# TensorE's instruction queue in the attention stage: one staging counter, fewer waits, wait values by one addition

## What was changed

GpSimd's three counters (maxima keys, score keys, value rows) become one, `s_stage`, which counts all copies in the order in which GpSimd makes them: six an iteration. Where a unit has no next unit to work ahead for, a copy counts twice, so that the number stays. TensorE waits 12 times an iteration in place of 20: the scores of quarters 0 and 2 share one wait on ScalarE and one on GpSimd, and those of quarters 1 and 3 share the first wait with the values ahead of them. Most wait values are made from the one before by one addition (`snap`), put between an earlier wait and the matmuls, where `settle` stood. In a block of maxima the two halves of the rows (`hh`) now alternate from one matmul to the next; before, both matmuls of one half came first. The loop's end stands behind a quarter's values; before, it stood ahead of them. At a unit's start and end some scores wait for a later exponential than before, and there the values, the transposes of the maxima and the maxima come in another order.

```diff
--- before.py
+++ after.py
@@ -799,8 +799,8 @@
-        (s_sc, s_pr, s_pv, s_mx, s_mr, s_km, s_ks, s_vs) = (sem(n) for n in [
-            "s_sc", "s_pr", "s_pv", "s_mx", "s_mr", "s_km", "s_ks", "s_vs"])
+        (s_sc, s_pr, s_pv, s_mx, s_mr, s_stage) = (sem(n) for n in [
+            "s_sc", "s_pr", "s_pv", "s_mx", "s_mr", "s_stage"])
@@ -817,8 +817,9 @@
             def __init__(self, eng):
                 self.eng = eng
                 self.reg_e, self.reg_k = eng.alloc_register("entries"), eng.alloc_register("key_blocks")
-                eng.reg_mov(self.reg_e, 0)
-                eng.reg_mov(self.reg_k, 0)
+                self.reg_z = eng.alloc_register("staged")
+                for reg in (self.reg_e, self.reg_k, self.reg_z):
+                    eng.reg_mov(reg, 0)
 
             def batch(self, b):
                 self.b = b
@@ -828,15 +829,18 @@
             def unit(self, U):
                 self.e = self.eng.snap(self.reg_e)
                 self.k = self.eng.snap(self.reg_k)
+                self.z = self.eng.snap(self.reg_z)
                 self.pr = self.eng.snap(self.k * 8 + (U * 4 + PRIME))
                 self.pv = self.eng.snap(self.k * 2 + PRIME)
 
             def lead_done(self):
                 self.eng.reg_add(self.reg_e, self.reg_e, self.n * 4 + 8)
+                self.eng.reg_add(self.reg_z, self.reg_z, self.n * 2 + 2)
 
             def unit_done(self, ahead, ahead2):
                 self.eng.reg_add(self.reg_e, self.reg_e, self.n * 4 + (4 if ahead2 else 0) if ahead else 2)
                 self.eng.reg_add(self.reg_k, self.reg_k, self.n)
+                self.eng.reg_add(self.reg_z, self.reg_z, self.n * 6)
 
         def schedule(eng, count, lead, unit):
             def one(T, g, ahead, ahead2):
@@ -999,26 +1003,16 @@
                                   start=False, stop=(w >= NW - 2), skip_group_check=True)
                 last.then_inc(s_mx, 1)
 
-            def maxima_keys(e, staged, m, slot):
-
-                if m % 2 == 0:
-                    pe.wait_ge(s_km, staged * 2 + (PRIME + m // 2 + 1))
-                pe.wait_ge(s_mr, e + (PRIME - 1))
-                settle(pe)
-
-            def maxima_half(g, m, slot, hh):
+            def maxima(g, m, slot, entries=1):
+
                 j = m // 2
                 for i in range(2):
                     sub = 2 * (m % 2) + i
-                    last = mm(ps_m[:, slot, hh, ITER * i:ITER * i + ITER],
-                              qm[half(hh), g, j, 128 * sub:128 * sub + 128], km[half(hh), j, :],
-                              start=True, stop=True)
-                return last
-
-            def maxima_block(g, e, staged, m, slot):
-                maxima_keys(e, staged, m, slot)
-                maxima_half(g, m, slot, 1)
-                maxima_half(g, m, slot, 0).then_inc(s_mx, 1)
+                    for hh in range(2):
+                        last = mm(ps_m[:, slot, hh, ITER * i:ITER * i + ITER],
+                                  qm[half(hh), g, j, 128 * sub:128 * sub + 128], km[half(hh), j, :],
+                                  start=True, stop=True)
+                last.then_inc(s_mx, entries)
 
             def turn_maxima(U, free):
 
@@ -1059,18 +1053,26 @@
                 local_scores(g, 0)
 
             def lead(b):
-                n, e, k = count.n, count.e, count.k
+                n, e, z = count.n, count.e, count.z
                 T = b * NQ
                 for j in range(2):
                     maxima_windows(T, 0, e, j)
                 with pe.Fori(0, n) as it:
                     for m in range(4):
-                        maxima_block(0, e + (it * 4 + (2 + m)), k + it, m, m % 2)
+                        if m % 2 == 0:
+                            pe.wait_ge(s_stage, z + it * 2 + (PRIME + m // 2 + 1))
+                        pe.wait_ge(s_mr, e + (it * 4 + (PRIME + 1 + m)))
+                        settle(pe)
+                        maxima(0, m, m % 2)
                 for j in range(2):
                     maxima_windows(T, 1, e + (n * 4 + 2), j)
                 turn_maxima(T * G, count.pr)
                 for m in range(4):
-                    maxima_block(1, e + (n * 4 + (4 + m)), k + n, m, m % 2)
+                    if m % 2 == 0:
+                        pe.wait_ge(s_stage, z + n * 2 + (PRIME + m // 2 + 1))
+                    pe.wait_ge(s_mr, e + (n * 4 + (PRIME + 3 + m)))
+                    settle(pe)
+                    maxima(1, m, m % 2)
                 local_first(T, 0, T * G, count.pr)
 
             def turn_sums():
@@ -1093,7 +1095,7 @@
-                n, e, k, pr, pv = count.n, count.e, count.k, count.pr, count.pv
+                n, e, z, pr = count.n, count.e, count.z, count.pr
@@ -1108,32 +1110,12 @@
                                       skip_group_check=True)
                     last.then_inc(s_pvl, 1)
 
-                def score(it, p, hh, banks, freed):
-
+                def score(p, hh, banks=None):
                     c, jj = p // 2, p % 2
-                    if jj == 0 and hh == 0:
-                        pe.wait_ge(s_ks, (k + it) * 2 + (PRIME + c + 1))
-                    pe.wait_ge(s_pr, pr + it * 8 + freed)
-                    settle(pe)
-                    mm(ps_s[:, banks[hh], :], ks[half(hh), c, jj, :], qe[half(hh), g, jj, :],
+                    mm(ps_s[:, (banks or PAIR_BANKS)[p][hh], :], ks[half(hh), c, jj, :], qe[half(hh), g, jj, :],
                        start=True, stop=True).then_inc(s_sc, 1)
 
-                FREED = [(3, 3), (4, 5), (7, 7), (8, 9)]
-
-                def quarter(it, p, more, banks=None, freed=None, entries=1):
-                    banks, freed = banks or PAIR_BANKS[p], freed or FREED[p]
-                    for hh in range(2):
-                        score(it, p, hh, banks, freed[hh])
-                    if more:
-                        maxima_keys(*more[1:])
-                        maxima_half(more[0], more[3], more[4], 0)
-                        maxima_half(more[0], more[3], more[4], 1).then_inc(s_mx, entries)
-
-                def values(it, c, part, end=False):
-                    if part == 0:
-                        pe.wait_ge(s_vs, (k + it) * 2 + (PRIME + c + 1))
-                        pe.wait_ge(s_pr, pr + it * 8 + (4 * c + 8))
-                        settle(pe)
+                def values(c, part, end=False):
                     n0 = Q // 2 * part
                     for h in range(HG):
                         last = mm(ps_o[32 * h:32 * h + VW, n0:n0 + Q // 2], vs[:, c, VW * h:VW * h + VW],
@@ -1141,88 +1123,151 @@
                     if part == 1:
                         last.then_inc(s_pv, 1)
 
-                def block_of(at, m, entry, slot=None):
-
-                    return (1 - g, e + entry, k + n + at, m, m % 2 if slot is None else slot) if ahead else None
-
-                def first_body():
-                    local_values()
-                    quarter(0, 2, block_of(1, 2, 2))
-                    values(0, 0, 0)
-                    quarter(0, 3, block_of(1, 3, 3))
-                    pe.wait_ge(s_mr, ex + (PRIME - 1))
-                    settle(pe)
-                    turn_sums()
-                    values(0, 0, 1)
-                    quarter(1, 0, block_of(2, 0, 5, 1))
-                    values(0, 1, 0)
-                    quarter(1, 1, block_of(2, 1, 6, 0), entries=2 - g)
-                    if g == 0:
-                        pe.wait_ge(s_on, PRIME + U + 1)
-                        pe.wait_ge(s_mr, ex + (PRIME + (2 if ahead else 1)))
-                        settle(pe)
-                        turn_outputs()
+                def both(p, more, windows, freed, staged, entry, following):
+
+                    pe.wait_ge(s_pr, freed)
+                    staged = pe.snap(staged)
+                    pe.wait_ge(s_stage, staged)
+                    entry = pe.snap(entry)
+                    for hh in range(2):
+                        score(p, hh)
+                    if more:
+                        pe.wait_ge(s_mr, entry)
+                        following = pe.snap(following)
+                        maxima(*more)
                     else:
-                        pe.wait_ge(s_onc, PRIME + T + 1)
-                        pe.wait_ge(s_mr, ex + (PRIME + (2 if ahead else 0)))
-                        settle(pe)
-                        projection()
-
-                def body(it):
-                    values(it - 1, 1, 1)
-                    quarter(it, 2, block_of(it + 1, 2, it * 4 + 4))
-                    values(it, 0, 0)
-                    if g == 0:
-                        pe.wait_ge(s_onc, PRIME + T + 1)
-                    quarter(it, 3, block_of(it + 1, 3, it * 4 + 5))
-                    values(it, 0, 1)
-                    quarter(it + 1, 0, block_of(it + 2, 0, it * 4 + 6))
-                    values(it, 1, 0)
-                    quarter(it + 1, 1, block_of(it + 2, 1, it * 4 + 7))
+                        following = pe.snap(following)
```

(192 more changed lines are left out.)

## What the kernel has to compute

```python
qkv = (x @ w_qkv).reshape(B, N, 3, H, hd).transpose(2, 0, 3, 1, 4)
q, k, v = (qkv[0], qkv[1], qkv[2])
...
local = jnp.abs(pos[None, :] - pos[:, None]) < LOCAL_WINDOW
mask = jnp.where(local[None, :, :] | high_info[:, None, :], 0.0, NEG_INF)
attn = jnp.einsum('bhid,bhjd->bhij', q, k) * scale + mask[:, None, :, :]
attn = jax.nn.softmax(attn, axis=-1)
out = jnp.einsum('bhij,bhjd->bhid', attn, v)
```

## Baseline

| | before |
|---|---|
| time, median of 3 | 7835.03 us (7829.08 to 7843.42) |
| profiled execution: its own time, span | 7838.36 us, 7836.1 us |
| TensorE matmul / VectorE / ScalarE / GpSimd busy | 77% / 63% / 55% / 32% |
| granted TensorE clock, mean of the span | 0.841 |

### One profiled run, no edit

One profiled execution on the slowest core, in us unless ns is written; L12 is line 12 of the kernel. 1 busy time (PEld: TensorE's weight loads), 2 busy tenths in 40 slices (PEclk: granted clock), 3 DMA queues, 4 the chain that ended last, 5 costly groups with the idle time before them and its releaser, 6 DMA issues. The chain is left out here.

```text
span 7836.1 us, 227725 instructions
## 1 busy us (share of the span) xinstructions
PE 6070.9 (77%) x65070; PEld 2716.2 (35%) x65071; DVE 4946.2 (63%) x5231; ACT 4285.1 (55%) x7527; POOL 2536.1 (32%) x5214
## 2 busy tenths in 40 slices
PE   1231879588888888888888888888888888864998
PEld 1111657233333333333333333333333333332554
DVE  5666334477677767775776766777677667744554
ACT  0000435266667656765666667566567756652443
POOL 5555750122222222222222222222222222201888
PEclk6565555699899989998998999899899989976999
DMA  4441877311010001001110111111100101110000
GB/s 73 85 77 22 225 195 161 71 36 23 21 32 21 20 18 32 22 20 31 23 24 22 35 23 24 31 23 24 30 22 20 23 19 23 24 42 14 27 27 29
DMA packets 673653, 336.26 MB, mean 43 GB/s; under 512 B 536840, under 2 KB 611656, under 8 KB 672456
## 3 DMA queue, kind: packets, MB, share of 16 engines
q1 hardware_dynamic: 598984, 300.70, 17.3%
q10 hardware_dynamic: 65792, 16.78, 1.0%
q0 software_dynamic: 8192, 8.40, 0.4%
HBM read 186.35 MB, written 136.85 MB: 41 GB/s over the span
## 5 line engine op out<-in xcount | busy, mean ns | idle before, releaser
L1349 DVE TENSOR_REDUCE a_mx<-a_ps_m 128x1024 f32 (+1 forms) x2752 | 3270.6, 1222 | 1281.4 <-PE a_ps_m L1013 1253.7
L1293 ACT ACTIVATE a_probs<-a_ps_s 128x512 f32<-128x512 f32 x5504 | 2982.3, 595 | 1036.7 <-PE a_ps_s L1118 1025.3
L1139 PE MATMUL a_ps_o<-a_probs,a_vs 128*9 128x256 f32 x22016 | 1752.6, 386 | 23.7 <-ACT a_probs L1293 4.1
L1118 PE MATMUL a_ps_s<-a_qe,a_ks 64*128 64x512 bf16 x5504 | 1372.0, 398 | 155.3 <-ACT a_probs L1281 84.9
L1013 PE MATMUL a_ps_m<-a_km,a_qm 64*128 64x256 bf16 x11008 | 1178.9, 290 | 179.3 <-DVE a_mx L1349 91.7
L1480 POOL COPY a_ks<-a_kc 128x256 bf16 x1376 | 550.6, 400 | 2212.4 <-PE a_ps_s L1118 1825.1
L1474 POOL COPY a_km<-a_kc 128x256 bf16 x1376 | 550.5, 400 | 1483.2 <-PE a_ps_m L1013 1227.4
L1118 PEld LDWEIGHTS a_ps_s<-a_qe,a_ks 64*128 64x128 bf16 x5504 | 398.4, 94 | 1384.9 <-issue 1316.4
L1013 PEld LDWEIGHTS a_ps_m<-a_km,a_qm 64*128 64x128 bf16 x11008 | 463.8, 96 | 770.2 <-issue 705.5
L1139 PEld LDWEIGHTS a_ps_o<-a_probs,a_vs 128*9 128x9 f32 x22016 | 365.1, 88 | 542.1 <-issue 515.5
L1281 ACT ACTIVATE a_probs<-a_ps_s 96x512 f32<-96x512 f32 x512 | 275.8, 588 | 478.2 <-PE a_ps_o L1139 294.5
(11 more groups left out here) (245 smaller groups left out, 6592.3 us busy)
## 6 DMA issues: line engine op xcount, KB each, us to landing
op_dram<-part SPq DMA_DIRECT2D x224, 256.0 KB
v_dram<-vt SPq DMA_DIRECT2D x64, 288.0 KB, 5.1
a_kl<-op_dram SPq DMA_DIRECT2D x256, 68.0 KB
op_dram<-part SPq DMA_DIRECT2D x32, 512.0 KB
a_qm<-op_dram SPq DMA_DIRECT2D x256, 64.0 KB, 2.0
a_qe<-op_dram SPq DMA_DIRECT2D x256, 64.0 KB, 1.9
xs<-in_x SPq DMA_DIRECT2D x16, 1008.0 KB
a_vl<-v_dram SPq DMA_DIRECT2D x128, 72.0 KB, 2.6
```

The lines of the kernel that those rows point to most:

```text
L1118: mm(ps_s[:, banks[hh], :], ks[half(hh), c, jj, :], qe[half(hh), g, jj, :], start=True, stop=True).then_inc(s_sc, 1)
L1139: last = mm(ps_o[32 * h:32 * h + VW, n0:n0 + Q // 2], vs[:, c, VW * h:VW * h + VW], probs[:, c, h, n0:n0 + Q // 2], start=False, stop=end, ...
L1293: nc.scalar.activation(probs[:, c, 2 * jj + hh, :], ps_s[:, banks[hh], :], ACT.Exp).then_inc(s_pr, 1)
L1349: v.tensor_reduce(out, ps_m[:, slot, :, :].rearrange("p hh (i n) -> p hh i n", i=2), AX.X, ALU.max).then_inc(s_mr, entries)
```

## Measured

Faster: a run takes 1.8% less time than it did.

The kernel after takes 7697.66 us in the median (7690.93 to 7704.33), the one before, beside it, 7837.22 us: a ratio of 0.9823, with a 95% interval of 0.9805 to 0.984. It is faster by 1.8%, about 140 us.

The account below looks back on a forecast made before the run. The prediction took TensorE's order of work to set the attention loop's pace, with VectorE's floor of 4.7 us an iteration close behind. It summed 7835 - 240 (loop) + 45 (units' ends) = 7640 us, range 7480 to 7790.

Parts of the forecast that it names:

- both of its terms: Whole kernel: 240 us gained in the attention loop, about 45 us given back at the units' ends.
- 0.48 us: TensorE, scores to maxima after a stopped queue: extra distance twice an iteration, read as waits and address arithmetic worked off singly.
- The rival: Loop: the 0.48 us is wake-up from ScalarE's and GpSimd's signals, so only the 45 us cost remains: 7880 us; slower 0.10.
- the floor: Attention loop: VectorE's four reductions, 4 x 1.18 = 4.7 us an iteration, against 5.68 us before.
- 0.35 us: Attention loop: gain counted as kept per iteration, out of up to 0.9 us removed, as the bank loops keep some waits.
- all 688 iterations: Attention loop: the 0.35 us kept was multiplied by 688 iterations (2752 reductions by four), giving 240 us.
- The alternation of the row halves: Neighbouring maxima matmuls on TensorE: may save about 0.1 us of a block's 0.38 us (estimate).
- one score at a unit's end that waits for two exponentials more: Unit's end: a longer wait, 128 times some 0.35 us (estimate), about 45 us given back.
- may also give a little back: Attention stage: TensorE's granted clock, about nine tenths in its slices, may cost a little; no size given.

## Looking back

### Why the prediction came out as it did: right in direction and in the mechanism of the gain, both of its terms too small, and the loss had another main cause

The prediction was 7640 us (7480 to 7790) and faster; the kernel took 7697.66 us, ratio 0.9823. It forecast a gain of 240 us in the loop and 45 us given back. The traces show 288 us gained and 152 us given back. The two misses partly cancelled, so that the sum came as near as 58 us is in part luck.

**The main cause of the gain is the shorter instruction queue of TensorE.** The prediction read it from one comparison: from the scores to the maxima behind them 0.23 us pass where the queue ran ahead, and 0.71 us where it had been stopped by a wait, although the reduction that the maxima wait for had been over for a microsecond (4013.70 to 4014.70 us of the span). It took the difference for waits and address arithmetic that are worked off one after the other. That was right, though the place was a long one: the median of the long distances is 0.61 us, which makes the difference 0.38 and not 0.48 us. In the changed kernel's steady iterations no such distance is left. With the 20 waits and their arithmetic put back into the changed kernel's loop, for the same counts or lower ones and with the matmuls in the same order, an iteration went from 4.704 to 5.326 us and the kernel from 7698 to 7920 us. The rival, that the difference is the time of the signals from ScalarE and GpSimd, falls with it: the changed kernel gets the same signals with and without those waits. The remaining 0.18 us of the 5.50 - 4.70 us belong to the rest of the change, the single counter and the loop's end among it, which no run told apart. The Trainium skill, "Perfetto Trace Analysis", section "Summary: the profiler window per engine type", says that a wait of an instruction that only the sequencer executes is hidden from the profile. The traces agree: the queue's work had no row of its own, and showed as a longer distance between matmuls (0.71 against 0.23 us) and as idle time put down to "issue" (0.18 us of it).

**How far the loop would fall** was mis-sized. The prediction named the floor, VectorE's four reductions of 1.18 us, but counted only 0.35 us an iteration as kept, for fear of what the two and three banks still hold up. The loop came down to the floor itself: 4.70 us, with thirteen of VectorE's reductions in 15.31 us without a break. The step that failed is "0.35 us": it was 0.80 us in the median.

**How often** was wrong the other way. The prediction multiplied by all 688 iterations. A unit has 5.4 on average, and its first and its last stand against other waits: the local band, the sums of the unit before, the transposes. Only 304 iterations are in steady state; they gained 221 us, and the 128 second ones 67 us. 0.35 us x 688 came near 288 us only because the two errors are opposite.

**The alternation of the row halves**, for which the prediction allowed about 0.1 us a block, gives nothing: alone in the kernel before it measured 7833 beside 7841 us (ratio 0.9992, 0.9982 to 1.0001), and without it the changed kernel took 7705 us. The four matmuls of a block start at about 0, 8, 109 and 125 ns in either order, so the halves overlapped already.

**What the units' ends give back** was the largest miss, 45 us for 152 us. The prediction priced one score at a unit's end that waits for two exponentials more, at 0.35 us a unit. The size is near what was measured: with the last iteration's order and waits undone, last iterations took 936 in place of 978 us, 42 us over 128 units, at full clock in both. That edit also moves the transposes and the values back, so the 42 us are not that one wait alone.

The prediction missed three things. The first scores of a unit (its "start") wait for one exponential more too; undoing that alone shortened the way from a unit's first exponential to its first iteration (iteration 1) from 527 to 475 us. At the unit's end a product of values moved ahead of the transposes of the maxima, and with it TensorE's wait for ScalarE's copies of them grew. And the granted clock, which "may also give a little back" without a price, is the main cause of what was lost. Iteration 1 lost 84 of the 152 us, while TensorE stood still in it no longer than before (39 against 54 us in sum) and its time at the lower level of the clock went from 417 to 715 us. Between two units TensorE stands still several times. The change let it stand still for 1.10 us in place of 0.24 us for ScalarE's copies, and for 0.93 us ahead of both first scores, where before only the second waited, 0.72 us. In and behind such a passage the granted clock can fall to 1.2 GHz, the lower of its two levels. In second units (the second group of four heads of a query block) iteration 1 was at 2.4 GHz in 36 of 56 cases before (6.30 us each) and in none after (7.93 us in the mean).

With start and end both undone and the loop left as changed, it is in 52 of 56 (6.08 us each), and the kernel takes 7477.51 us, ratio 0.9548 (0.9528 to 0.9568): 220 us less than the changed kernel. The start alone gives back 47 us and the end alone 105 us; the other 68 us come only when both are gone. Five matmuls with zero weights in the 1.10 us standstill made the kernel 80 us faster (7617 us), with the order and the waits left as changed, which shows that the standstill itself, and not only the order around it, costs time. Of what start and end undone together give back, the 42 us of the last iterations came at full clock, from waits and order alone, and the 106 us of iteration 1 (1015 to 909 us) came from the clock, since TensorE stood still there for longer (71 against 39 us in sum); how the rest divides is not settled, since each wait that is taken away also changes the clock. Nor do the runs show what decides in the single case. In the kernel before, all 56 second units have the same standstills within 0.2 us, and 36 kept the full clock and 20 did not; with start and end undone the first standstill is longer than before, 0.57 against 0.24 us, and 52 kept it.

The Trainium skill, "TensorE: Matmul & The Clock Gate", section "Loop structure matters more than you think", puts it so: "Whether your matmuls stay warm is determined by your loop nest". The traces agree as far as this: in the steady loop the granted clock was 1.00 before and after, and within the units it fell only in and behind the passage from one unit to the next (0.59 in iteration 1 of one second unit, against 1.00 with start and end undone). But the same passage left it full in 36 units of the kernel before and not in 20.

So the change holds two changes. The loop's part is worth more than the kernel shows, about 360 us (7837 to 7478 us); the edits at the units' starts and ends, made with it, took 220 us of that back.

### What to carry to other kernels

Compare the distance between two instructions of one engine where its queue ran ahead with the same distance where it had been stopped: a difference that no data explains is queue work, and it can be worked out ahead, in the shade of a wait or of long matmuls. Multiply what a steady iteration gains by the steady iterations only, and read the first and last ones by themselves. When waits are merged or work is moved in front of a hand-over to another engine, look at how long TensorE then stands still and at the granted clock behind it: with some tenths of a microsecond more standstill the iteration behind took 8.26 in place of 6.12 us here. Compare many such passages and not one, as passages with the same standstills went both ways.

### What the runs showed of the hardware

- No single standstill ahead of second units is long. In the changed kernel TensorE stood still for 1.10, 0.49, 0.72 and 0.93 us in the unit shown, and the granted clock was 0.59 in the iteration behind. With start and end undone it was 0.57, 0.45, 0.72 and 0.72 us, and the clock stayed at 1.00. In the kernel before it was 0.24, 0.45, 0.72 and 0.72 us, and the clock was 0.77 in the unit shown, as it fell in 20 of 56. So the lengths of these standstills do not decide it alone.
- More work made the kernel faster: five matmuls with zero weights a unit, 80 us less.
- The same 64 small matmuls took 1.89 us at the lower level and 1.08 us at the full clock.
- The four 64-row matmuls of a block of maxima start at about 0, 8, 109 and 125 ns, whether the program alternates the halves of the rows or takes one half first.
- 20 waits an iteration with their register arithmetic, in place of 12, cost TensorE 0.62 us an iteration (5.326 against 4.704 us), with no row of their own in the profile.
